# Load of a coming block ahead of the store of a finished one, on SyncE's queue

**Profiler page.** How to read it: one execution, slowest core, us unless ns; L and a number is a source line. 1 busy time by engine, 2 the same in 40 slices (tenths; PEclk the granted TensorE clock), 3 DMA queues, 4 the chain that set the end, 5 groups by cost and what they waited for, 6 DMA issues and landing times.

```text
span 2119.2 us, 39516 instructions
## 1 busy us (share of the span) xinstructions
PE 1892.2 (89%) x12240; PEld 1458.9 (69%) x12240; DVE 1473.1 (70%) x5026; ACT 1214.2 (57%) x3005; POOL 1208.1 (57%) x1376
## 2 busy tenths in 40 slices
PE   4568877888998998998998998998999999999998
PEld 4567766655665665665665665665676688888887
DVE  5566856765684685685684684685665488888887
ACT  4356757646556556556556556556555555555554
POOL 6887855284386386385385386386364444444444
PEclk9978988989999999999999999999999999999999
DMA  7567887320031031030030031031023111111110
GB/s 251 172 223 264 269 301 258 119 74 12 6 103 28 8 101 29 9 103 26 20 91 26 9 100 28 9 100 29 4 58 115 37 41 41 39 34 39 40 33 29
DMA packets 106695, 173.74 MB, mean 82 GB/s; under 512 B 13408, under 2 KB 65016, under 8 KB 105592
## 3 DMA queue, kind: packets, MB, share of 16 engines
q1 hardware_dynamic: 83448, 118.42, 17.0%
q0 software_dynamic: 20736, 52.52, 8.0%
q10 hardware_dynamic: 2304, 0.28, 0.2%
HBM read 80.33 MB, written 90.84 MB: 81 GB/s over the span
## 4 chain that ended last, share of the span: by engine, by line
PE 45%; DVE 17%; POOL 12%; issue 11%; ACT 8%; DMA 5%; SPq 1%; DVEq 0%; ACTq 0%; POOLq 0%
PE bank L717 8%; PE bank L719 6%; PE bank L718 6%; PE bank L1000 4%; PE bank L989 4%; PE bank L960 4%; PE bank L971 4%; PE bank L931 3%; POOL spots_d L1889 3%; ACT prob L1277 2%; DVE st L1366 2%; POOL prob L1940 2%; DVE x L1529 2%; DMA z_row<-made_d,home 2%; PE bank L962 1%
## 5 line engine op out<-in xcount | busy, mean ns | idle before, releaser
L1940 POOL TENSOR_TENSOR prob<-prob,rden 128x512 f32<-128x512 f32 x320 | 338.0, 1057 | 456.1 <-DVE rden L1735 452.5
L1277 ACT ACTIVATE prob<-prob,nmax 128x256 f32<-128x256 f32 x512 | 255.9, 502 | 404.1 <-DVE nmax L1717 404.1
L1717 DVE CUSTOM_DVE_ANT_0 prob<-bank,mask 128x256 f32<-128x256 f32 x512 | 195.3, 418 | 103.6 <-PE bank L960 102.5
L1604 DVE SCALAR_TENSOR_TENSOR xb<-bank,gate,xb 128x256 f32<-128x256 f32 x512 | 211.8, 476 | 55.5 <-PE bank L719 54.7
L960 PE MATMUL bank<-kT,qT 64*128 64x256 f32 x1024 | 212.5, 433 | 22.8 <-DVE nmax L1717 22.2
L1865 POOL TENSOR_TENSOR hl<-hf,hh 128x512 fp32r<-128x512 f32 x128 | 164.9, 1294 | 113.4 <-ACT hh L1098 108.8
L971 PE MATMUL bank<-ident,prob 128*128 128x128 f32 x1280 | 199.6, 279 | 19.6 <-POOL prob L1940 19.6
L971 PEld LDWEIGHTS bank<-ident,prob 128*128 128x128 f32 x1280 | 155.0, 143 | 78.5 <-POOL prob L1940 31.0
L1729 DVE COPY probT<-bank 128x512 f32<-128x512 f32 x160 | 110.1, 688 | 120.6 <-PE bank L971 119.8
L1097 ACT ACTIVATE hf<-bank,b1s 128x512 f32<-128x512 f32 x128 | 88.2, 689 | 171.6 <-PE bank L719 168.1
L989 PE MATMUL bank<-probT,V 128*64 128x128 f32 x2048 | 170.2, 287 | 8.2 <-ACT oT_s L1293 6.6
(11 more groups left out here) (254 smaller groups left out, 5461.5 us busy)
## 6 DMA issues: line engine op xcount, KB each, us to landing
xin<-spots_d SPq DMA_DIRECT2D x85, 256.0 KB, 4.1
made_d<-yout SPq DMA_DIRECT2D x85, 256.0 KB, 3.7
xb<-in_L_attn_x SPq DMA_DIRECT2D x16, 512.0 KB, 6.3
x<-in_L_attn_x SPq DMA_DIRECT2D x8, 1024.0 KB, 6.5
x_d<-x SPq DMA_DIRECT2D x8, 1024.0 KB, 4.5
xb<-x_d SPq DMA_DIRECT2D x16, 512.0 KB, 3.8
out<-xb SPq DMA_DIRECT2D x16, 512.0 KB, 2.9
spots_d<-zeros SPq DMA_DIRECT2D x24, 256.0 KB
```

Source lines behind the costliest of these rows:

```text
L1277: act.activation(prob[j % NP][:, h, :], src, ACT.Exp, bias=nmax[:, j % 4, h:h + 1], scale=-1.0 if light else 1.0, accum_out=den[:, j % 4, ...
L1604: dve.scalar_tensor_tensor(out=x, in0=bank[ob][:, (t % 2) * D:(t % 2 + 1) * D], scalar=gate[:, k % 2, t, e:e + 1], in1=x, op0=ALU.mult, op ...
L1717: ins = dve.tensor_tensor_reduce(prob[j % NP][:, h, :], bank[g % NS][:, 0:KEYS], mask[:, which, :], -1.0, 3e38, ALU.add, ALU.min, nmax[:, ...
L1940: pool.tensor_tensor(prob[j % NP][:, :, :], prob[j % NP][:, :, :], rden[:, j % 4, :].unsqueeze(2).broadcast_to([P, 2, KEYS]), ALU.mult).th ...
```

**Starting point.**

| what | before |
|---|---|
| time, median of 3 (lowest to highest) | 2117.42 us (2114.1 to 2122.3) |
| the profiled execution: its time, its span | 2120.96 us, 2119.2 us |
| TensorE matmul, VectorE, ScalarE, GpSimd busy | 89%, 70%, 57%, 57% of the span |
| turns of the 85 blocks: first and last start | 89.5 us, 383.7 us |
| load of a block, issue to landing, least / median / most | 2.6 / 4.1 / 10.2 us |
| store of a block, issue to landing, median | 3.7 us |
| SyncE's queue at the store, waiting for `yout`, 86 to 400 us | 134.1 us in 61 waits, longest 9.3 |
| SyncE's queue at the load, waiting for the turn, 86 to 400 us | 24.5 us in 21 waits, longest 4.7 |

**Reference program.**

```python
x = x + 0.5 * ffn(layernorm(x))
# ffn: 8 experts of 256 -> 128 -> 256, two of them chosen for each token
router_logits = x @ router_w + router_b
top_k_weights, top_k_indices = lax.top_k(softmax(router_logits), 2)   # weights made to sum to 1
h1 = gelu(einsum('btd,nde->btne', x, W1) + b1)
out_per_expert = einsum('btne,nef->btnf', h1, W2) + b2
output = sum(out_per_expert * routing_mask[..., None], axis=-2)
```

**Patch.** In each tick SyncE's queue first issues the load of the coming block and then the store of the finished one; before, it was the other way round. The waits of both stay as they are, and nothing else is changed.

```diff
             for tau in range(TICKS):
+                for s_ in step_at(tau + 3):
+                    block_load(s_)
                 for s_ in step_at(tau - 7):
                     block_store(s_)
-                for s_ in step_at(tau + 3):
-                    block_load(s_)
                 for k in group_at(tau + 6, 0):
```

**Predicted.** The gain within the blocks' 290 us was capped by TensorE's 20.4 us of waits for arriving blocks. The terms 2 + 2 + 1 - 1 gave 4 us, or 0.2%, so 2113 us, range 2106 to 2123 us.

**Effect.** Run time stayed within half a per cent, down by 0.21%.

| | before | after |
|---|---|---|
| time, median of 15 (lowest to highest) | 2117.32 us (2112.06 to 2122.3) | 2112.34 us (2109.97 to 2117.41) |
| ratio, 95% interval | | 0.9979 (0.9969 to 0.9988) |
| the profiled execution: its time, its span | 2120.96 us, 2119.2 us | 2110.97 us, 2109.2 us |
| last turn of a block starts | 383.7 us | 374.6 us |

The change makes the kernel 5 us faster, 2.5 to 6.6 by the interval. The two profiled executions differ by 10.0 us, and 9.1 of that is there when the last block is turned: in this pair the difference arises among the blocks, and what follows them passes it on. Other executions are less even: over the ten traces of this document, the rest of the span from the start of VectorE's work on the last block takes 1726.1 to 1733.7 us, though no kernel differs there. So a lead of the blocks in one trace is not a gain in time by itself.

What follows compares the result with a forecast made beforehand.

Steps and rivals of the forecast that it cites:

- A steady tick gains almost nothing: In ticks away from bursts, the load moves up by at most the store's issue, below 1 us; most loads already arrive in time.
- The second batch, 2 us: At the second batch's start, the change was expected to win about as much as at the third, about 2 us.
- The third batch, 2 us: At the third batch's first load, the zeros go around 275.85 instead of 278.75, behind load and store; about 2 us won.
- The load behind the weight stores, 1 us: The load at 337.30, late by 9.01 us behind weight stores and a block's store, leaves ahead of that store; 1 us won.
- One microsecond off for stalls of VectorE: At both batch starts one more finished block waits behind the zeros, VectorE can stall on its result buffer; 1 us off.
- The stated way to a slower kernel: Stores held behind each batch's first load, some 9 us, stall VectorE on four result buffers; about 2130 us; slower by over 0.5%: 0.07.

**Why the prediction was right, and where a step of it was not.**

The prediction was 2113 us, a gain of 4 us out of 20.4 that TensorE waits for blocks; measured were 2112.34 us and a gain of 5 us. The sum came close in part by luck: the 2 us counted for the third batch did not come, the second batch and the load behind the weight stores brought more than was counted, and the stalls were larger.

- **The main cause.** A block's load, and all that stands behind it on SyncE's queue, no longer waits for VectorE's result of another block. With the same order, but with that wait put back ahead of the load, the time was 1.0011 of the kernel before (0.9995 to 1.0027), while the change measured 0.9979 (0.9969 to 0.9988) and, once more, 0.9982 (0.9965 to 0.9998). TensorE's waits for arriving blocks fell from 20.4 to 11.4 and 10.2 us in two traces of the change; with the wait put back they were 17.6 us.
- **Against its strongest rival,** the load's place ahead of the store's 256 KB in the transfer queue: it is there in full when the wait is put back, and there the gain is gone, though this also counts what the stores held back cost: VectorE waited 16.4 us for stores to empty a result buffer, 10.6 us with the change and 3.0 before. With the load first only in the seven ticks that follow the large weight stores the time was 1.0006 of before (0.9992 to 1.0021). The Trainium skill, DMA: Bandwidth & Descriptors, section Queues, rings and completion order, says that each transfer engine takes the descriptors of a queue in ring order; by that rule the place ahead would be worth something by itself, and these two runs show no such gain in the time.
- **Against TensorE's clock as a rival:** the mean granted clock, as a share of full speed, was 0.9744 in the second set of runs of the change and 0.9740 in the runs of before beside it. Among those runs of before, 0.001 more of it went with 1.5 us less. By this estimate the clock makes up 0.6 us of the 2.6 us between the two medians.
- **A steady tick gains almost nothing.** This held where nothing else is in the queue: the lead over the trace of before went from 4.28 us at block 28 to 4.06 at block 49, and from 8.93 at block 72 to 9.05 at block 84. But the loads left 14.4 and 14.6 us, in two traces of the change, instead of 13.4 us ahead of their block's first work on VectorE, and that is worth something at the bursts: with the order changed in all ticks except the seven from the second batch's start and the seven behind the weight stores, 2.1 us were still won between blocks 18 and 27 and 3.1 us between 69 and 71. The time, 0.9994 of before (0.9975 to 1.0013), does not resolve it.
- **The second batch, 2 us.** The place was right: from block 18 to block 27 the kernel before took 36.4 us, and 32.8 and 33.3 us in the two traces of the change, 3.1 to 3.7 us less, so 2 us were too few. The zeros left at 170.50 instead of 172.44 us. With the load first only in the seven ticks from there on, 2.6 us were won in the same stretch, but nothing in the time (1.0001 of before, 0.9985 to 1.0016).
- **The third batch, 2 us: this step failed.** The zeros left 6.85 us sooner by the clock of the trace, at 271.90 against 278.75, of which about 4 us had been won earlier. But the batch's first load left only 3.68 us sooner, and the blocks there were 4.06 us ahead at block 48 and 3.73 us at block 54: nothing was won, and TensorE waited 7.2 and 6.4 us for the batch's first block, in the two traces of the change, instead of 5.8. The transfers were still busy with what had been issued ahead. The share of the 16 transfer engines in 40 slices, then packets, megabytes and mean rate, from the first zeros' issue to the load's, before (278.75 to 288.07 us) and after (271.9 to 284.39 us):

```profile
DMA  9999999999979977997999499969968992000000
...
DMA packets 1537, 2.78 MB, mean 299 GB/s; under 512 B 178, under 2 KB 178, under 8 KB 1537
```

```profile
DMA  9999999999999999999999999996554310000000
...
DMA packets 1993, 3.72 MB, mean 298 GB/s; under 512 B 249, under 2 KB 249, under 8 KB 1992
```

  The mean rate is the same, 299 and 298 GB/s, but 3.72 MB were moved instead of 2.78. The zeros are 2.1 MB of either. By estimate the 0.94 MB more take 3.2 us at that rate, and 3.17 us were lost. It was no chance of one trace: from the first zeros to the load it took 9.3 us before, 9.1 to 10.0 in the four kernels changed in other ticks only, and 12.5 and 12.2 us in the two traces of the change (10.8 and 11.2 in two more kernels with the load first there). Zeros that start earlier behind transfers still under way land hardly earlier.
- **The load behind the weight stores, 1 us.** This step failed too, in its size and in its reason. Between blocks 69 and 71 the change won 3.8 and 3.9 us, not 1. The reason given was that the load overtakes a block's store behind the weight stores; with the load first only there, 0.5 us were won. With the load first only in the second batch's first tick and in the tick that issues the weight stores, 3.3 us were won: in that tick the load leaves before the wait for the result, and the weight stores follow that wait 0.8 us sooner. But with the load first in all ticks except those two, 2.5 us were won as well, so in the traces this tick suffices for most of it and is not needed for most of it.
- **One microsecond off for stalls of VectorE.** It was there and larger: waits for stores to empty a result buffer rose from 3.0 to 10.6 us, and to 11.2 us in the second trace of the change. The longest of them, 7.2 us, falls where TensorE waits as long for the third batch's first block, so not all of it is paid for.
- **The stated way to a slower kernel,** stalls on the result buffers at the batch starts: the longest such wait, 7.2 us, came at the third batch. It goes with what was not won there, but no run separates the two.

What stays open is how the 5 us divide among the ticks. Each part of the change that was run has a ratio whose interval holds 1, and all of them show some gain of the blocks in the trace. Without the change in just two ticks, the second batch's first and the one that issues the weight stores, the time was 1.0002 of before (0.9986 to 1.0018), and with the change in these two alone 0.9998 (0.9984 to 1.0012): neither keeps the gain. Single executions of the same kernel differ by several us, the trace of before is one of 3.6 us above its median, and four kernels that are as before up to the second batch started block 18 already 1.4 to 2.1 us ahead of it.

**What to carry to other kernels.**

On a queue that issues in order, ask of every transfer which wait it stands behind, not which bytes: put a load whose own condition is met ahead of a store that still waits for a result. The gain is capped by the time that the consumer really waits for arrivals, here 20.4 us of 2119, and the stores that are held back ask for their buffers in return. To tell order from waiting, run the new order with the old wait put back. The total of the queue's waits does not tell it: it was 108.6 us with the gain and 107.7 us with the wait put back and the gain gone.

**What was not expected of the hardware.**

Eight writes of zeros issued 6.85 us sooner let the load behind them go only 3.68 us sooner: from the first zeros to that load 3.72 MB were moved at 298 GB/s, where it had been 2.78 MB at 299 GB/s. An earlier issue mostly lengthened the queue. And taking the issue of one load, 0.8 us, out from between a store and a burst of large stores was followed by 3.3 us won at the next blocks; why it grows fourfold, and why most of that also came without it, no run shows.
